# Loading expert weights during the last attention and taking ring loads off the SyncE queue

### What is the reference?

```python
xn = rms_norm(x, g_norm) * (1.0 + scale) + shift          # scale, shift = emb @ W_emb + b_emb
q, k, v = heads(xn @ W_qkv);  q, k = rms_norm(q, g_q), rms_norm(k, g_k)
o = softmax(q @ k.T * d ** -0.5) @ v
y = o + o @ W_out
h = y @ down_w + down_b
logits = y @ router_w + router_b - COST_LAMBDA * cost
topv, topi = top_k(softmax(logits), 2);  gate = softmax(topv)
for k in range(2):
    mask = one_hot(topi[..., k], 8);  acc = 0
    for e in range(8):
        hm = h * mask[..., e:e + 1]
        acc = acc + (gelu(gelu(hm) @ w1[e] + b1[e]) @ w2[e] + b2[e])
    out = out + acc * gate[..., k:k + 1]
out = out + 0.1 * (gelu(gelu(h) @ shared_w1 + shared_b1) @ shared_w2 + shared_b2)
return x + out @ up_w + up_b + gelu(y) @ core_w + core_b
```

### Which lines change?

Six slots of the ring are laid over the SBUF area of the QKV weights, which are not read any more once the last sequence is projected. The shared expert's block and blocks 0 to 4 are loaded there by SyncE at the head of the last attention. The remaining blocks, `w_up` and the refills of the ring are issued by GpSimd in the second phase. The columns of biases are transposed on the host and loaded in the first phase. The positions of the halves in the attention steps move. The bias of the output is added by GpSimd one attention later for most sequences, between its other work.

```diff
+        early = sbt("early", [P, EARLY * 4 * LC * BLK], F32R)
+        MISC = 2
+        def load_slot(eng, ring_slot, k, done):
+            eng.dma_start(ring_slot.rearrange("p w s n -> p (w s n)").bitcast(F32),
+                          split_dram[:, 2 * k + 2:2 * k + 4, :, :].rearrange("p w s n -> p (w s n)")).then_inc(done, 16)
-            w_qkv = pair("w_qkv", [P, KC, 3 * D])
+            w_qkv = [early[:, i * KC * 3 * D:(i + 1) * KC * 3 * D].rearrange("p (c n) -> p c n", c=KC) for i in range(2)]
-            HALF_STEPS = [(12, 18)] + [(0, 4, 8, 11, 15, 19)] * (NB - 1)
+            HALF_STEPS = [(9, 13)] + [(1, 4, 7, 10, 13, 16)] * (NB - 1)
...
+                sp.dma_start(b1_col[:], a["e_b1"]).then_inc(d_misc, 16)
+                sp.dma_start(sb1_col[:], a["s_b1"]).then_inc(d_misc, 16)
...
                 for b in range(NB):
+                    if b == NB - 1:
+                        sp.wait_ge(e_qkv, 6 * NB)
+                        sp.wait_ge(d_split, 16 * (2 + 2 * (EARLY - 1)))
+                        load_slot(sp, ring_early[:, SHARED_SLOT], -1, d_ws)
+                        for k in range(EARLY - 1):
+                            load_slot(sp, ring_early[:, k], k, d_early)
                     for s in HALF_STEPS[b]:
                         store_half(half_at[b, s])
...
+                def between(b, n):
...
+                    if n < TB:
+                        pool.wait_ge(v_xs, TB * (b + 1))
+                        pool.wait_ge(a_ssx, TB * (b + 1))
+                        bias(b * TB + n)
...
                 load_gh(0)
-                sp.dma_start(ring_t[:, SHARED_SLOT, :, :, :].bitcast(F32), split_dram[:, 0:2, :, :]).then_inc(d_ws, 16)
-                with nc.allow_non_contiguous_dma(reason="columns of biases"):
-                    sp.dma_start(sb1_col[:], a["s_b1"].rearrange("(c p) -> p c", p=P)).then_inc(d_b1, 16)
                 load_gh(1)
-                load_blocks(sp, 0, B0[2])
-                with nc.allow_non_contiguous_dma(reason="columns of biases"):
-                    sp.dma_start(b1_col[:], a["e_b1"].rearrange("(c p) -> p c", p=P)).then_inc(d_misc, 16)
-                sp.dma_start(corr_rhs[E:2 * E, :], a["e_b2"]).then_inc(d_misc, 16)
-                sp.dma_start(corr_rhs[2 * E:KX, :], a["s_b2"].unsqueeze(0)).then_inc(d_misc, 16)
                 load_gh(2)
                 load_gh(3)
-                load_blocks(sp, B0[2], RING - 1)
-                sp.dma_start(w_up_t[:].bitcast(F32), split_dram[:, NHALF - LC:NHALF, :, :]).then_inc(d_up, 16)
+                sp.dma_start(corr_rhs[E:2 * E, :], a["e_b2"]).then_inc(d_corr, 16)
+                sp.dma_start(corr_rhs[2 * E:KX, :], a["s_b2"].unsqueeze(0)).then_inc(d_corr, 16)
                 sp.wait_ge(d_slots, 16 * 2 * NT)
...
-                    if e >= 1:
-                        k0 = RING - 1 if e == 1 else RING + B0[e - 1]
-                        k1 = min(RING + B0[e], NEB)
-                        if k0 < k1:
-                            sp.wait_ge(e_y, first[e] * 2 + Y0)
-                            load_blocks(sp, k0, k1)
...
                 scatter(pool, NB - 1)
+                load_blocks(pool, EARLY, RING)
+                pool.dma_start(w_up_t[:].bitcast(F32), split_dram[:, NHALF - LC:NHALF, :, :]).then_inc(d_up, 16)
+                pool.wait_ge(e_y, Y0)
+                load_blocks(pool, EARLY - 1, EARLY)
+                for e in range(1, E):
+                    k0, k1 = RING + B0[e - 1], min(RING + B0[e], NEB)
+                    if k0 < k1:
+                        pool.wait_ge(a_expert, e)
+                        load_blocks(pool, k0, k1)
```

More of the change, by code:

```diff
@@ L97, in adaln_moe_program @@
         gh_tok = sbt("gh_tok", [P, TB, L])
+        KX = 2 * E + 1
+        b1_col = sbt("b1_col", [P, NEB * HB])
+        sb1_col = sbt("sb1_col", [P, HB])
         before = sbt("before", [P, P], BF16)
@@ L104, in adaln_moe_program, with expert_of @@
         picked_slot = sbt("picked_slot", [P, 2, TB, E])
+        EARLY = 6
+        SHARED_SLOT = EARLY - 1
+        early = sbt("early", [P, EARLY * 4 * LC * BLK], F32R)
+        ring_early = early[:].rearrange("p (r w s n) -> p r w s n", r=EARLY, w=2, s=2)
+        d_misc, d_ws, d_early, d_we = sem("d_misc"), sem("d_ws"), sem("d_early"), [sem(f"d_we{e}") for e in range(E)]
+        MISC = 2
+        def load_slot(eng, ring_slot, k, done):
+            eng.dma_start(ring_slot.rearrange("p w s n -> p (w s n)").bitcast(F32),
+                          split_dram[:, 2 * k + 2:2 * k + 4, :, :].rearrange("p w s n -> p (w s n)")).then_inc(done, 16)
+        def expert_of(k):
+            return next(e for e in range(E) if B0[e] <= k < B0[e + 1])
         v_step = Sem(sem("v_step"))
@@ L150, in pair @@
                 return sb(name + "_hi", shape, F32R), sb(name + "_lo", shape, F32R)
-            w_qkv = pair("w_qkv", [P, KC, 3 * D])
+            w_qkv = [early[:, i * KC * 3 * D:(i + 1) * KC * 3 * D].rearrange("p (c n) -> p c n", c=KC) for i in range(2)]
+            assert 2 * KC * 3 * D == EARLY * 4 * LC * BLK
             w_out = pair("w_out", [P, KC, D])
@@ L375, in _, with bias @@
                 pc.inc(pool.memset(v_tok[:, :, :, DH:VW], 1.0))
+                def bias(i):
+                    pool.tensor_tensor(resid[:, i, :], resid[:, i, :], bias_out[:, 0, :], ALU.add).then_inc(p_bias, 1)
+                def between(b, n):
+                    if n == 0 and b == 0:
+                        pool.wait_ge(d_bias, 32)
+                        pool.tensor_tensor(bias_out[:, 0, :], bias_out[:, 0, :], bias_out[:, 1, :], ALU.add).then_inc(p_bias, 1)
+                        pool.wait_ge(p_bias, 1)
+                    if n < TB:
+                        pool.wait_ge(v_xs, TB * (b + 1))
+                        pool.wait_ge(a_ssx, TB * (b + 1))
+                        bias(b * TB + n)
                 g_b = gqk[:].unsqueeze(1).to_broadcast([P, HEADS, DH])
@@ L392, in _ @@
                             pool.tensor_tensor(q, q, g_b, ALU.mult).then_inc(p_gq, 1)
+                        if b >= 1:
+                            between(b - 1, n)
                     if b >= 2:
                         scatter(pool, b - 2)
[L395 to L403, removed]
+                for n in range(4):
+                    between(NB - 1, n)
                 scatter(pool, NB - 2)
@@ L1012, in pair, with ring_slot @@
                 return sb(name + "_hi", shape, F32R), sb(name + "_lo", shape, F32R)
-            KX = 2 * E + 1
             QB = 2
             acc = sb("acc", [P, NT, L])
-            ring_t = sb("ring", [P, RING, 2, 2, LC * BLK], F32R)
-            ring = ring_t[:, :, :, 0, :], ring_t[:, :, :, 1, :]
-            SHARED_SLOT = RING - 1
+            ring_late = sb("ring_late", [P, RING - EARLY, 2, 2, LC * BLK], F32R)
+            def ring_slot(r):
+                return ring_early[:, r] if r < EARLY else ring_late[:, r - EARLY]
             ghT_f = sb("ghT_f", [P, 2, QB * LC * SEQ])
@@ L1028, in adaln_moe_program @@
             y_slots = sb("y_slots", [P, 2, L])
-            b1_col = sb("b1_col", [P, NEB * HB])
-            sb1_col = sb("sb1_col", [P, HB])
             w_up_t = sb("w_up", [P, LC, 2, D], F32R)
@@ L1045, in adaln_moe_program @@
             corr_rhs = sb("corr_rhs", [KX, L])
-            table_of, told = sb("table_of", [1, 1]), sb("told", [1, 1])
+            table_of, told = sb("table_of", [1, 1]), sb("told", [1, E + 1])
             accT = pair("accT", [P, 2, LC * P])
@@ L1052, in adaln_moe_program @@
             assert NT * P == 2 * QB * LC * SEQ and LC * BLK == D == UNIT
-            d_gh, d_misc, d_out = [sem("d_gh0"), sem("d_gh1")], sem("d_misc"), sem("d_out")
-            d_b1, d_ws, d_we = sem("d_b1"), sem("d_ws"), [sem(f"d_we{e}") for e in range(E)]
+            d_gh, d_out = [sem("d_gh0"), sem("d_gh1")], sem("d_out")
             d_pad, d_xs, d_y, d_m = sem("d_pad"), sem("d_xs"), sem("d_y"), [sem("d_m0"), sem("d_m1")]
@@ L1064, in adaln_moe_program @@
             e_x, a_xhi, v_xlo = sem("e_x"), sem("a_xhi"), sem("v_xlo")
-            d_up = sem("d_up")
+            d_up, d_corr, a_expert = sem("d_up"), sem("d_corr"), sem("a_expert")
             e_count, v_count = sem("e_count"), sem("v_count")
@@ L1086, in step_of @@
                 return 1 + (MAXB - nb) * HB if (k, hb) == (nb - 1, HB - 1) else 1
-            MISC = 3
             def first_tiles(eng, first, upto):
@@ L1104, in load_blocks @@
             def load_blocks(eng, k0, k1):
[L1106 to L1110, removed]
+                for k in range(k0, k1):
+                    load_slot(eng, ring_slot(k % RING), k, d_we[expert_of(k)])
             def image_rows(eng, start, row, n_tiles):
@@ L1204, in _ @@
                 act.activation(table_of[:], ident[0:1, 0:1], ACT.Gelu).then_inc(a_table, 1)
-                act.wait_ge(d_b1, 16)
+                act.wait_ge(d_misc, 16 * MISC)
                 first = []
@@ L1218, in _ @@
```

(18 more changed lines are left out.)

### What does the profiler show before the change?

The page is one execution under the profiler, slowest core; times in us unless marked ns, Lnnn a source line. Parts: engine busy times, 40 slices in busy tenths (PEclk is TensorE's granted clock), DMA queues, the critical chain, the costliest instruction groups (busy, mean ns, idle before and its releaser), DMA issues. The chain is left out here.

```text
span 919.9 us, 15143 instructions
## 1 busy us (share of the span) xinstructions
PE 791.2 (86%) x5521; PEld 713.5 (78%) x5521; DVE 595.4 (65%) x1333; ACT 411.1 (45%) x732; POOL 150.9 (16%) x145
## 2 busy tenths in 40 slices
PE   4769899999999999999999998865637979999698
PEld 4658888888888888888888887765637969999664
DVE  2676758868877877877877857646413425544487
ACT  2473465455455455555455454432313424443211
POOL 0212302032032031031131130021000000000274
PEclk9978999999999999999999998997868979999889
DMA  6449103303303302302212203229936552211155
GB/s 223 174 158 310 59 24 103 104 36 103 104 35 104 104 35 98 108 37 100 100 42 95 102 34 114 81 72 300 415 109 211 200 183 69 69 46 34 46 175 169
DMA packets 56352, 107.78 MB, mean 117 GB/s; under 512 B 12361, under 2 KB 32218, under 8 KB 53474
## 3 DMA queue, kind: packets, MB, share of 16 engines
q1 hardware_dynamic: 47498, 93.05, 29.0%
q0 software_dynamic: 3072, 8.39, 2.7%
q10 hardware_dynamic: 5720, 5.51, 1.7%
HBM read 59.23 MB, written 47.71 MB: 116 GB/s over the span
## 5 line engine op out<-in xcount | busy, mean ns | idle before, releaser
L886 PE MATMUL ps_pv<-v_rows,att 128*128 128x96 f32 x1024 | 132.7, 274 | 5.6 <-ACT att L471 5.2
L886 PEld LDWEIGHTS ps_pv<-v_rows,att 128*128 128x128 f32 x1024 | 126.1, 193 | 7.3 <-issue 7.3
L652 DVE TENSOR_REDUCE rowmax<-ps_s 128x2 f32<-128x512 f32 x128 | 88.2, 690 | 40.2 <-PE ps_s L842 39.8
L471 ACT ACTIVATE att<-ps_a 128x512 f32<-128x512 f32 x128 | 76.3, 596 | 71.4 <-PE ps_a L867 71.3
L775 PE MATMUL ps_mm<-w_qkv_hi,xt_hi 128*128 128x512 f32 x180 | 83.2, 462 | 16.0 <-DVE xt_lo L586 8.6
L1398 PE MATMUL ps_s<-ring,hid_hi 128*128 128x256 f32 x440 | 88.2, 298 | 9.4 <-DVE hid_lo L1270 9.4
L386 POOL TENSOR_TENSOR sq<-qkraw 128x512 f32<-128x512 f32 x32 | 35.0, 1094 | 307.4 <-ACT qkraw L449 307.4
L1268 DVE CAST hid_hi<-hid_f 128x256 fp32r<-128x256 f32 x118 | 34.3, 291 | 74.2 <-ACT hid_f L1197 73.0
L1398 PEld LDWEIGHTS ps_s<-ring,hid_hi 128*128 128x128 f32 x440 | 72.3, 202 | 10.9 <-issue 6.3
L1189 POOL DMA_INDIRECT ghT_hi<-y_scratch,y_idx x32 | 33.3, 1040 | 252.2 <-issue 251.9
L777 PE MATMUL ps_mm<-w_qkv_hi,xt_lo 128*128 128x512 f32 x180 | 72.9, 405 | 0.0
(11 more groups left out here) (269 smaller groups left out, 2010.5 us busy)
## 6 DMA issues: line engine op xcount, KB each, us to landing
split_scratch<-half_split SPq DMA_DIRECT2D x44, 512.0 KB, 2.9
ring<-split_scratch SPq DMA_DIRECT2D x21, 1024.0 KB, 10.1
half_src<-in_e_w SPq DMA_DIRECT2D x40, 256.0 KB, 3.3
y_scratch<-gh_tok SPq DMA_DIRECT2D x1, 6400.0 KB, 22.8
y_scratch<-y_slots ACTq DMA_DIRECT2D x21, 256.0 KB, 2.1
gh_tok<-slots_scratch SPq DMA_DIRECT2D x21, 256.0 KB, 2.6
resid<-in_x SPq DMA_DIRECT2D x8, 512.0 KB, 7.2
out<-resid SPq DMA_DIRECT2D x16, 256.0 KB, 2.2
```

What stands on the lines that cost most here:

```text
L471: act.activation(att[:, h % 4, :], b_a[h % 2][:], ACT.Exp).then_inc(a_exp, 1)
L652: dve.tensor_reduce(rowmax[:, (h // HG) % 2, :, h % HG], b_s[h % 2][:].rearrange("p (t k) -> p t k", t=TB), AX.X, ALU.max).then_inc(v_max, 1)
L886: mm = pe.matmul(b_pv[:, o:o + PVW], att[:, h % 4, k * SEQ + t * P:k * SEQ + (t + 1) * P], v_rows[:, k, h * VW:h * VW + PVW], start=k == 0 ...
```

### How fast was the old version?

| what | value |
| --- | --- |
| time, median of 3 runs | 919.26 us (918.89 to 922.14) |
| time of the profiled execution | 921.63 us |
| its span | 919.9 us |
| PE busy | 791.2 us (86%) |
| DVE busy | 595.4 us (65%) |
| ACT busy | 411.1 us (45%) |
| POOL busy | 150.9 us (16%) |
| queue of the ring loads (q1) | 93.05 MB, 29.0% of 16 engines |

### Did it help?

Faster: a run takes 2.6% less time than it did.

The kernel after takes 895.37 us (median of 4 runs, 893.12 to 899.28) against 919.61 us (median of 4, 918.89 to 922.14). The ratio is 0.9736, with a 95% interval from 0.9696 to 0.9776: 24 us less. The profiled execution took 893.12 us, with a span of 891.3 us against 919.9 us, so the traces show 28.6 us of difference, a little more than the medians.

What follows compares the result with a forecast made beforehand. The prediction took SyncE's queue and its transfers, not TensorE, as the bound where the change acts. It summed 919 - 25 (to the first expert tile) - 7 (refills) + 3 (last attention) = 890 us, range 877 to 906.

Steps and rivals of the forecast that it cites:

- 25 us up to the first tile: Second phase, up to the first expert tile: bias load and ring loads leaving SyncE's queue were to gain 25 us together.
- start some 10 us earlier and go out in 10: Stores of zeros before the first expert tile: start some 10 us earlier, take about 10 instead of 24 us.
- about 4 of the 7.5 us: Start of the shared expert: about 4 of 7.5 us go, since its activations no longer compete with ring loads.
- Bound by SyncE's queue and the transfers in it: Where the change acts, SyncE's queue and its transfers were said to bound the kernel, not TensorE.
- 7 us at the refills: Expert tiles read behind refills come sooner on their own queue: 7 of 9.3 us of waits besides the longest saved.
- 3 us lost in the last attention: Last attention: six 1 MB loads ahead of a half's store delay ScalarE's exponentials, costing about 3 us.
- Late biases on GpSimd cost nothing: GpSimd adding the output bias one attention later was to cost nothing; no gain was counted for it.
- The rival that the forecast named: GpSimd's loads crowd out stores of zeros as before, last attention stalls 10 us or more: about 927 us; slower given 0.04.

Runs made afterwards that it cites:

- the run with idle adds: Kernel after plus 16 GpSimd adds of bias-add size, results unread, where the kernel before had its bias adds; 899.59 us, ratio 0.9767.

### Why was the prediction right, and where it was not?

The forecast of 890 us and the measured 895.4 us are close, and the direction was right. That the number is so close is partly luck: the sum put a saving of some 10 us at nothing and a loss of 16 us at 3, and these two errors nearly cancel.

The main cause of the measured 24 us is a part that the sum left out. GpSimd's adds of the output bias no longer run beside VectorE's subtractions; with that change alone the kernel took 909.9 us against 920.4 us. The other parts, each tried by itself, gave less. With the refills of the ring put back on SyncE the kernel took 904.1 instead of 895.4 us. With the bias columns transposed on the host as the only change it took 913.6 against 920.4 us. With the six early loads, which the change puts at the head of the last attention, kept in the second phase it took 897.8 us. The four differences add up to about 28 us, which is a little more than the medians' 24 us and as much as the 28.6 us between the two traces.

The part that the forecast made its main gain came true in its place: the first expert tile is read 42.4 instead of 62.0 us after the attention ends. But 12.1 us of these 19.6 come from moving six loads of 1 MB into the last attention, which in exchange got 16.2 us longer.

- **25 us up to the first tile: 19.6 measured.** The forecast let the stores of zeros, which SyncE has to make before that read, start some 10 us earlier and go out in 10; they started 11.3 us earlier and took 13.6 instead of 23.4 us. (The 3.6 us apiece that the forecast gave them before hold for four of the eight; the others took 0.4 us.) An earlier start would have needed faster VectorE work: the chain of waits after shows that SyncE waits there for the routing of the tiles, and no longer for its queue. The forecast also took about 4 of the 7.5 us of TensorE's wait at the start of the shared expert off, as if that were a wait for transfers; it stayed at 7.2 us. The chain shows what stands there (ScalarE's table load, and VectorE's work on the gates until the split of the shared expert's input):

```profile
617.75 1.28 ACT L1224
...
623.06 0.23 DVE gx L1320
623.28 0.61 DVE ghT_hi L1283
623.92 1.24 DVE ghT_lo L1285
...
632.44 0.19 DVE route_i L1347
632.69 0.46 SPq L1169
...
633.63 0.45 SPq L1170
```

- **Bound by SyncE's queue and the transfers in it: by the transfers.** That the other loads left SyncE's queue was hardly a help before the first tile: with the early loads kept in the second phase and the others on GpSimd, the stores of zeros took 27.5 us, no less than the 23.4 us before, and the first tile was read 54.5 us after the attention, against 55.6 us with all loads on SyncE and only the bias columns changed. DMA moved 388 to 419 GB/s from 640 to 660 us in the kernel before. The Trainium skill, page "DMA: Bandwidth & Descriptors", section "Issuing engines are not separate DMA queues", says that issuing engines share the same DMA engines; this case agrees, with the 27.5 us.

- **7 us at the refills: 9.5 measured.** The first to the last tile read took 162.9 instead of 172.4 us, and 170.1 us again with the refills put back on SyncE. The mechanism was as forecast: tile reads stood behind 1 MB loads in one queue, and the two late ones took 7.59 and 10.54 us to land instead of 2.60. The forecast did not name one more thing: ahead of a refill SyncE's program waits until TensorE is done with the slot, and the tile read behind it waits too. In the chain of waits before, SyncE goes on to the refill, and then to the read, only as TensorE's products end at 695.33 us. Which share either has was not tried apart:

```profile
693.60 1.73 PE ps_s L1398 x12
695.34 0.34 SPq L1109
```

  Of TensorE's waits for tiles besides the longest, 4.8 of 9.3 us are left. About 4 us more are its busy time, 151.7 instead of 155.7 us for the same matmuls at a mean granted clock of 0.95 instead of 0.92 (155.8 us at 0.93 with the refills put back); the forecast had no such term.

- **3 us lost in the last attention: 16.2 measured.** The mechanism was right and the term mis-sized. The forecast took the 10.1 us in which one load lands and left most of it to slack. The store of a half, one of the pieces of expert weights that are split between the attention's steps, stood behind all six loads, ScalarE waited 13.5 us for it, and behind this wait in ScalarE's order stand the copies that TensorE needs, so that TensorE stood still for 9.7 us. From 544 to 565 us, through this standstill and past it, its granted clock was 0.50 to 0.53, about the lower of its two levels (1.2 GHz); with the loads behind the last store it was so low only from 545 to 555 us. The same 394 matmuls took 57.4 us of busy time in that attention instead of 52.1. With the six loads behind the last store the last attention took 64.9 instead of 78.2 us and the kernel 886.5 us. Of the 3 us that remain over the 62.0 us of before, 1.7 us are TensorE's busy time (granted clock 0.89 instead of 0.92). Whether the closer steps of the halves cause the rest was not tried alone; ScalarE still waits up to 2.55 us for a store there.

- **"Late biases on GpSimd cost nothing": they save about 10 us.** This is the step that failed. The forecast looked for someone who waits for the sums, and found nobody. What counted was what else runs while GpSimd adds: VectorE's two subtractions of 128x512 took 4.30 us beside the adds and 1.47 us without them, and TensorE waited for them in six sequences, 9.1 us in all. With the bias add moved alone the first seven sequences ended 13.0 us earlier; about 10 us of that come from the adds, and the rest goes with a higher granted clock. The signs were in the trace of the kernel before: that line's 16 instructions take 688 ns in the median and 3,723 ns at most.

The rival that the forecast named, a crowd before the first tile and a stall of 10 us or more in the last attention, was right on the stall. The crowd, stores of zeros that take as long as before, came only while the early loads were kept in the second phase (27.5 us). The 927 us for that case were given without a sum.

On balance the early loads, as placed, gain 1 to 2 us.

### What carries over to other kernels?

A load that is moved into a quiet stretch must stand behind whatever a pipelined engine waits for in the same queue, and not ahead of it: here the same six loads cost 13 us more in one order than in the other. A second queue relieved the small reads that stood behind large loads (8 us), but where the DMA engines were full it gave 1 us, and 6 MB less to move gave 12. Before work on GpSimd is called free, compare the shortest and the longest duration of the VectorE lines that run beside it.

### What did the runs show of the hardware?

- A VectorE subtraction whose two operands lie in SBUF (128x512, fp32) takes 0.69 us alone. Two of them took 4.30 us beside two GpSimd adds of the same size, that is 2.8 us more, and the adds took 2.53 us in all, as long as elsewhere (1.28 us each). Here it is VectorE that waits, about as long as the adds last, also where nothing depends on the adds (3.69 us). The Trainium skill, page "SBUF — State Buffer", section "SBUF: two separate sides", calls the port pair that VectorE and GpSimd share an exclusive lock, also for a VectorE operation with two SBUF inputs; this case's 4.30 us against 1.47 us agree.
- It can be GpSimd that waits as well: in the run with idle adds one bias add took 1.74 instead of 1.28 us beside another pair of VectorE subtractions, which took 3.48 instead of 1.28 us. And it is not only large operations: in the kernel before two VectorE operations of 128x64 took 0.85 and 1.19 us beside the adds, and 0.18 and 0.20 us without them.
- A load of 20 KB in packets of single numbers held SyncE's queue for 14.34 us, while a load of 1 MB is issued in 0.43 us. With the columns transposed on the host there are 5,120 fewer packets under 512 B (7,241 instead of 12,361).
- A half's store, issued at 542.7 us behind six loads of 1 MB, released ScalarE at 557.4 us; in the kernel as a whole such a store lands in 2.9 us in the median.
